# Attention tails: the reciprocals of a head pair dealt out over the next pair

**Profile.** One profiled execution on the slowest core, in us unless ns is written; L12 is line 12 of the kernel. 1 busy time (PEld: TensorE's weight loads), 2 busy tenths in 40 slices (PEclk: granted clock), 3 DMA queues, 4 the chain that ended last, 5 costly groups with the idle time before them and its releaser, 6 DMA issues. The chain is left out here.

```text
span 5230.6 us, 42345 instructions; the slowest of 8 cores (5176.6 to 5230.6 us)
## 1 busy us (share of the span) xinstructions
PE 2993.0 (57%) x12366; PEld 1076.5 (21%) x12366; DVE 2023.4 (39%) x3238; ACT 1942.1 (37%) x2427; POOL 139.3 (3%) x246
## 2 busy tenths in 40 slices
PE   0000455777676321455677777322898799267687
PEld 0000222111111111222111111111333233123233
DVE  3334212244444444322343543544444344353433
ACT  0001344767666122344667667121222122142422
POOL 0000001000000000000000000000000000100000
PEclk9999888888888655788788888555997788688898
DMA  7574100100000122000100000114111111423231
GB/s 245 201 248 133 37 37 37 37 17 27 15 17 3 59 81 69 33 37 38 48 15 16 27 16 3 59 62 139 41 46 44 57 45 48 146 65 107 94 121 61
DMA packets 140105, 343.42 MB, mean 66 GB/s; under 512 B 42405, under 2 KB 75237, under 8 KB 135782
## 3 DMA queue, kind: packets, MB, share of 16 engines
q1 hardware_dynamic: 108330, 206.18, 11.8%
q0 software_dynamic: 31552, 134.53, 7.2%
HBM read 218.87 MB, written 117.60 MB: 64 GB/s over the span
## 5 line engine op out<-in xcount | busy, mean ns | idle before, releaser
L693 ACT ACTIVATE ptil<-sc,negM 128x1024 bf16<-128x1024 f32 x1024 | 1051.6, 1144 | 471.4 <-PE sc L623 470.5
L704 PE MATMUL accA<-ptil,dch 128*65 128x512 bf16 x1024 | 449.4, 439 | 247.8 <-DVE tmpB L724 246.8
L620 PE MATMUL sc<-qch,kch 64*128 64x512 bf16 x1024 | 419.3, 410 | 72.5 <-DMA dch<-vd_sp 24.5
L623 PE MATMUL sc<-qch,kch 64*128 64x512 bf16 x1024 | 430.0, 420 | 0.0
L706 PE MATMUL accB<-ptil,dch 128*65 128x512 bf16 x1024 | 425.2, 415 | 0.0
L717 DVE COPY lbufA<-accA 1x512 f32<-1x512 f32 x64 | 43.8, 685 | 826.2 <-PE accB L706 810.3
L1173 PE MATMUL p2a<-w2q,ring 128*128 128x512 bf16 x1024 | 245.7, 405 | 177.3 <-DVE outt L1190 152.1
L999 ACT ACTIVATE hsb<-pcA,convb_s 128x512 bf16<-128x512 f32 x128 | 88.0, 687 | 543.2 <-PE pcA L990 535.3
L157 ACT ACTIVATE stat<-stat 128x1 f32<-128x1 f32 x128 | 26.0, 203 | 685.0 <-DVE stat L152 685.0
L966 PE MATMUL pwA<-xqd,w1q 128*128 128x512 bf16 x1024 | 262.1, 402 | 28.5 <-DVE hsc L975 28.4
L966 PE MATMUL pwB<-xqd,w1q 128*128 128x512 bf16 x1024 | 260.7, 401 | 0.0
(11 more groups left out here) (215 smaller groups left out, 4580.7 us busy)
## 6 DMA issues: line engine op xcount, KB each, us to landing
xr<-x SPq DMA_DIRECT2D x64, 512.0 KB, 4.3
hs_sp<-hsb SPq DMA_DIRECT2D x64, 512.0 KB, 2.6
ring<-hs_sp SPq DMA_DIRECT2D x8, 4096.0 KB, 15.1
wstg<-w1t SPq DMA_DIRECT2D x4, 4096.0 KB, 20.0
wstg<-w1t POOLq DMA_DIRECT2D x4, 4096.0 KB, 24.8
wstg<-w2t SPq DMA_DIRECT2D x4, 4096.0 KB, 21.4
wstg<-w2t POOLq DMA_DIRECT2D x4, 4096.0 KB, 27.5
x_sp<-x2t SPq DMA_DIRECT2D x32, 512.0 KB, 2.7
```

The costliest lines, as they stand in the source:

```text
L620: TE.matmul(sc[sl][:, 0:512], kc_[0:64, kt * 128:(kt + 1) * 128], qc_[0:64, qc * 512:(qc + 1) * 512], start=True, stop=True, tile_position ...
L623: smmv[g] = st.inc(TE.matmul(sc[sl][:, 512:1024], kc_[64:128, kt * 128:(kt + 1) * 128], qc_[64:128, qc * 512:(qc + 1) * 512], start=True, ...
L693: expv[pl] = ss.inc(S.activation(ptil[pl][:], sc[sl][:], AF.Exp, bias=negM[:, p:p + 1], scale=1.0))
L704: TE.matmul(accA[:], dc4[:, kt, 0:65], ptil[pl][:, 0:512], start=(kt == 0), stop=(kt == NKT - 1))
```

**Old kernel.**

- time, median of 2 runs: 5213.08 us (5203.94 to 5222.23)
- time of the profiled execution: 5232.12 us
- its span, slowest core: 5230.6 us
- busy over the span: TensorE, VectorE, ScalarE: 2993.0, 2023.4, 1942.1 us
- attention of the first sequence, first to last value multiplication: 925.5 to 1684.8 us
- stretch 1028 to 1125 us (one pair long): TensorE, VectorE, ScalarE busy: 73.80, 42.69, 66.09 us of 97
- granted TensorE clock in that stretch: 0.82

**Reference program.**

```python
B, T, _ = hidden_states.shape            # 16, 2048, 1024; 16 heads of 64
q, k = apply_rope(q, k, cos, sin)
scale = 1.0 / jnp.sqrt(jnp.float32(HD))
scores = jnp.einsum('bhqd,bhkd->bhqk', q, k) * scale
attn = jax.nn.softmax(scores, axis=-1)
out = jnp.einsum('bhqk,bhkd->bhqd', attn, v)
```

**Patch.**

`flush_tailA` inverts one quarter of the sums per call instead of all four, and is called at steps 2, 10, 18 and 26 of the next pair instead of once at step 0. `flush_tailB` is called at step 36 instead of step 32. VectorE's wait on its own earlier work, which stood only at a pair's first chunk, stands at the end of every chunk. After the last pair all is done at once, as before.

```diff
-                    def flush_tailA():
+                    def flush_tailA(r):
                         nonlocal erv_
-                        ep, erv = pend[0]
-                        st.wait(V, bcv)
-                        sv.wait(V)
-                        for r in range(4):
-                            V.reciprocal(invrA[0:1, r * 512:(r + 1) * 512],
-                                         lbufA[0:1, r * 512:(r + 1) * 512])
-                            erv_ = sv.inc(V.reciprocal(
-                                invrB[0:1, r * 512:(r + 1) * 512],
-                                lbufB[0:1, r * 512:(r + 1) * 512]))
+                        if r == 0:
+                            st.wait(V, bcv)
+                            sv.wait(V)
+                        V.reciprocal(invrA[0:1, r * 512:(r + 1) * 512],
+                                     lbufA[0:1, r * 512:(r + 1) * 512])
+                        erv_ = sv.inc(V.reciprocal(
+                            invrB[0:1, r * 512:(r + 1) * 512],
+                            lbufB[0:1, r * 512:(r + 1) * 512]))
...
-                        if i == 0 and pend[0] is not None:
-                            flush_tailA()
-                        if i == 2 * NKT and pend[0] is not None:
+                        if pend[0] is not None and i in (2, 10, 18, 26):
+                            flush_tailA((2, 10, 18, 26).index(i))
+                        if i == 2 * NKT + 4 and pend[0] is not None:
                             flush_tailB()
...
                             st.wait(V, avv3[pl])
-                            if qc == 0:
-                                sv.wait(V)
-                                if p >= 2:
-                                    dtb[p % 2].wait(V, dmaBv[p % 2])
+                            sv.wait(V)
+                            if qc == 0 and p >= 2:
+                                dtb[p % 2].wait(V, dmaBv[p % 2])
...
-                    flush_tailA()
+                    for r_ in range(4):
+                        flush_tailA(r_)
                     flush_tailB()
```

**After the run.** Change in run time: -1.9%.

The changed kernel takes 5108.94 us (median of 11 runs, 5099.75 to 5151.77), the kernel before on the same chips 5203.9 us (10 runs). The ratio is 0.9814, with a 95% interval of 0.9786 to 0.9841: about 97 us less. That is faster beyond doubt; whether by more than 2% the interval leaves open.

What follows compares the result with a forecast made beforehand. Attention was taken to run at ScalarE's pace, one exponential of about 1.0 us a step, except where TensorE stands still. 140 us gained less 14 us given back nets 126: 5213 - 126 = 5087 us, range 5058 to 5118.

Steps and rivals of the forecast that it cites:

- the reciprocals: First chunk boundary of a pair: ScalarE's wait falls from about 12.0 to 2.0 us, 14 times, 140 us gained.
- The likeliest case: Whole kernel: faster by over 2%, chance 0.78.
- A block of up to four reciprocals: Ahead of a chunk's copies: at most four reciprocals, 13.1 us, should be over when the chunk of some 18 us ends.
- The step that failed: Middle of the pair: moving the broadcast four steps off the boundary gives back 14 x 1.0 = 14 us.
- The two stops: Middle of the pair: broadcast 11.2 us plus boundary 2.00 make 13.2 against 12.71, so 0.5 us is lost.
- The clock: Middle of the pair: two stops may bring TensorE's fall to its lower clock about twice, estimated at 0.5 us more.
- The way out that the prediction named: Pair's middle: broadcast keeps 12.71 us, boundary adds 2.0, low-clock steps 1.5; 49 us back, about 5122 us, within 2% (0.21).

**Why the prediction was right about the reciprocals and short about the broadcast.**

The forecast was 5087 us, from 5058 to 5118; the kernel took 5108.94 us, 0.9814 of before (0.9786 to 0.9841). The time lies in the range, in part by luck: the forecast counted from 5213 us, while the kernel before took 5203.9 us beside the change. The forecast gain was 126 us, the measured one is about 97. The likeliest case, faster by over 2%, was not reached, though the interval touches it.

- **The main cause of the gain is that the reciprocals no longer stand ahead of the copies that TensorE waits for.** With the reciprocals dealt out and the broadcast (TensorE spreading the inverses over 64 partitions) left in its place, the kernel took 5066.93 against 5199.89 us, 133 us less (0.9744); the forecast had 140. The copies at a pair's first chunk end started 0.17 us after the last reciprocal before; after the change they wait 5.15 us for TensorE. The stop of ScalarE there, 10.80 and 13.11 us in two pairs before, was 2.79 us in a pair after; over all pairs and cores it fell from 12.1 to 2.2 us in the mean, where the forecast had 12.0 to 2.0. The wait that the change adds at every chunk end is worth the 0.07 us between the stop at a boundary with nothing but copies before (2.00 us) and after (2.07). A block of up to four reciprocals, 13.1 us, does fit into a chunk, as the prediction reckoned. The Trainium skill, "TensorE: Matmul & The Clock Gate", section "Architectural detail: the array is 16× 32×32, not 1× 128×128", calls VectorE's queue strict first in, first out. The trace agrees, by the 0.17 us.

- **The step that failed is the price of moving the broadcast four steps off the boundary (chunk end) at the middle of the pair: 14 us forecast, 36 us measured** (0.9814 for the change, 0.9744 without the move). With the broadcast moved and the reciprocals left as they were, the kernel was slower, 5245.16 against 5199.89 us (1.0105). The step held two terms of about 0.5 us a pair, one for two stops instead of one, one for TensorE's lower clock.

- **The two stops were sized well.** The forecast was 11.2 us for the broadcast without the boundary's copies, and 2.0 for the boundary. With TensorE kept busy in every boundary stop by eight multiplications whose results nobody reads, the broadcast's stop was 11.1 us in the mean and the boundaries' 2.07 us; with the broadcast left at the boundary and the other stops filled, its one stop was 13.0 us in the mean (91.0 in 7 in the first sequence). So splitting costs 0.1 to 0.2 us a pair.

- **The clock was mis-sized, 0.5 us a pair forecast against 2.9.** In the attention of both sequences the move costs 1415.6 - 1375.9 = 39.7 us, and with the stops filled in this way 1341.0 - 1342.4 = -1.4 us; the difference of 41 us over 14 pairs is 2.9 us a pair. The granted clock there is 0.862 with the move and 0.884 without; with the stops filled it is 0.935 and 0.923. In one pair of the trace, the stop of 2.47 us at the middle boundary leaves a multiplication of 0.41 us at 0.64, and the broadcast four steps later begins at the lower clock: 1.11 us for its first multiplication, where it took 0.64 us when it followed a chunk directly. Its stop is then 13.16 us, with the boundary's 2.73 on top. Only 20 of 112 broadcasts began wholly slow like this one; but in 107 there were slow steps between the two stops, 0.8 us a pair in the mean, and the broadcast's stop was 11.98 us in the mean against 11.1 with the stops filled. Filling the middle stop alone gave back 21.6 of the 39.7 us.

- **What stays open:** in the change nearly all of the move's price lies in the chunk with the broadcast, 33.15 us against 30.66 with the broadcast left in place. Filling the middle stop alone brings this chunk to 30.92 us, but then the two chunks ahead of it take 39.0 us instead of 38.5; with the broadcast left in place it was 38.1. These are steps at the lower clock too, since they vanish when all boundaries are filled (36.7 us). Why a boundary loses the clock more often in one order of the stops than in another was not settled.

- **The way out that the prediction named**, the broadcast keeping its whole 12.71 us beside a new stop of 2.0 us and 1.5 us of slow steps, gave back 49 us and ended at 5122 us. It had the right place and was nearer in size than the forecast's 14: 36 us were given back. Its parts were not those measured: in the mean the broadcast kept 11.98 of its 12.71 us, the boundary added 2.33, and the rest were slow steps.

The Trainium skill, "TensorE: Matmul & The Clock Gate", section "A second HAM failure mode: psum-queue depth-cycling", says of another kernel, one that cycled through banks of the accumulator memory, that short idle spells of TensorE between groups of multiplications, often repeated, made its clock go back and forth and cost time between the bursts. The trace agrees: in 600 us of the second sequence's attention the granted clock of the change is 0.84 in the mean, of two levels, and in 550 us of it with the stops filled 0.94.

**What to carry to other kernels.**

When slow work of an engine is put off, look at which of its instructions another engine will wait for next, and keep the block ahead of it shorter than the time until then: here four reciprocals (13.1 us) fit into a chunk of some 18 us and eight did not. Think twice before taking a stop off a boundary where another stop already stands: two stops that overlapped were 39.7 us cheaper here than the same stops four steps apart, though no cheaper once TensorE's clock was kept up. Price a stop of TensorE with the steps behind it, at the lower clock; where the stop cannot be removed, multiplications whose results nobody reads can keep the clock up, as they did here at the price of one spare accumulator bank.

**What the runs showed of the hardware.**

- Unread work made the kernel faster: 8 multiplications of 128x512 at every chunk boundary brought the change from 0.9814 to 0.9649 of the time before, while the boundaries went on stopping ScalarE for 2.07 us.
- A stop of TensorE as short as 2.47 us was followed by steps at its lower level, 1.2 GHz (0.64 us a multiplication). In TensorE's timeline of the kernel before, a stop of 2.40 us was not; the next value multiplication took 0.41 us:

```profile
1179.24 0.38 PE L704 MATMUL accA<-ptil,dch 128*65 128x512 bf16 x1 [2.40 <-DVE tmpB L724]
...
1180.09 0.41 PE L704 MATMUL accA<-ptil,dch 128*65 128x512 bf16 x1
```

The length does not decide it. Of the 496 such stops in the change's trace, all of 2.46 to 2.54 us, the four value multiplications behind the stop took over 0.5 us in the mean after 286 and less after 210, and both kinds span the same lengths.
- A chunk whose boundary loses the clock took about 20.5 us from boundary to boundary in the change (ScalarE resumes at 1107.15 and at 1127.64 us), against 18.3 us when it is kept (1058.62 to 1076.88 us with all boundary stops filled).
